# Gated FFN with integer grids on one core: last gate unit by banks, passes of the up stage spread over three engines, last product by halves

**Profiler page.** The page is one execution under the profiler, slowest core; times in us unless marked ns, Lnnn a source line. Parts: engine busy times, 40 slices in busy tenths (PEclk is TensorE's granted clock), DMA queues, the critical chain, the costliest instruction groups (busy, mean ns, idle before and its releaser), DMA issues.

```text
span 498.0 us, 6971 instructions
## 1 busy us (share of the span) xinstructions
PE 467.1 (94%) x2542; PEld 306.2 (61%) x2542; DVE 347.6 (70%) x648; ACT 278.5 (56%) x325; POOL 42.8 (9%) x51
## 2 busy tenths in 40 slices
PE   4899999998999979989999999999949999999997
PEld 3787885987488548754444444444414444588886
DVE  6464683687257754769443558999988888898874
ACT  3795241634151200528334379999977677888760
POOL 1111111242013110210000000000100000000000
PEclk9999999998999998999999999999969999999999
DMA  8920000200020020020000000000000000234432
GB/s 246 327 91 1 0 2 12 74 1 1 0 86 0 1 84 2 0 86 0 0 0 0 0 0 0 0 0 1 1 0 0 0 0 0 85 107 128 144 113 103
DMA packets 20671, 21.11 MB, mean 42 GB/s; under 512 B 826, under 2 KB 20393, under 8 KB 20649
## 3 DMA queue, kind: packets, MB, share of 16 engines
q1 hardware_dynamic: 20628, 20.82, 13.2%
q10 hardware_dynamic: 20, 0.00, 0.0%
HBM read 12.43 MB, written 8.39 MB: 42 GB/s over the span
## 4 chain that ended last, share of the span: by engine, by line
PE 56%; issue 17%; DVE 14%; ACT 10%; POOL 1%; DMA 1%; ACTq 0%; POOLq 0%; DVEq 0%
PE ps L672 11%; PE ps L647 10%; PE ps L652 5%; PE ps L495 4%; PE ps L491 4%; PE ps L474 4%; PE ps L499 4%; ACT ag L863 3%; PE ps L537 3%; ACT hid L870 3%; PE ps L454 3%; DVE hid L1279 2%; ACT gq L858 2%; PE ps L440 1%; PE ps L463 1%
## 5 line engine op out<-in xcount | busy, mean ns | idle before, releaser
L647 PE MATMUL ps<-xh,wuh 128*128 128x512 f16 x192 | 73.9, 385 | 9.3 <-DVE gq L1304 7.4
L647 PE MATMUL ps<-xh,wul 128*128 128x512 f16 x192 | 73.8, 384 | 0.0
L652 PE MATMUL ps<-xl,wuh 128*128 128x512 f16 x192 | 58.0, 384 | 0.0
L1251 DVE TENSOR_REDUCE cols<-hid x12 | 27.4, 2286 | 30.5 <-ACT hid L852 30.5
L852 ACT ACTIVATE hid<-ps 128x2048 f32 x12 | 22.5, 1875 | 34.5 <-PE ps L652 34.5
L647 PEld LDWEIGHTS ps<-xh,wuh 128*128 x192 | 19.0, 99 | 34.7 <-issue 11.2
L672 PE MATMUL ps<-wdh,oh 128*128 128x256 f16 x168 | 37.4, 273 | 0.0
L672 PE MATMUL ps<-wdl,oh 128*128 128x256 f16 x168 | 37.4, 273 | 0.0
L647 PE MATMUL ps<-xh,wgh 128*128 128x512 f16 x96 | 36.4, 379 | 0.7 <-DVE xh L1239 0.7
L647 PE MATMUL ps<-xh,wgl 128*128 128x512 f16 x96 | 36.4, 379 | 0.0
L491 PE MATMUL ps<-cw,aT 77*128 77x256 f32 x128 | 35.5, 392 | 0.9 <-ACT cols L801 0.9
(11 more groups left out here) (199 smaller groups left out, 945.9 us busy)
## 6 DMA issues: line engine op xcount, KB each, us to landing
x_scratch<-xa SPq DMA_DIRECT2D x4, 1024.0 KB, 4.4
xo<-x_scratch SPq DMA_DIRECT2D x16, 256.0 KB, 2.7
out_dram<-xo SPq DMA_DIRECT2D x15, 256.0 KB, 2.2
xa<-in_x SPq DMA_DIRECT2D x3, 1024.0 KB, 12.1
xa<-in_x SPq DMA_DIRECT2D x4, 256.0 KB, 4.7
wv<-in_L_xattn_W_qv SPq DMA_DIRECT2D x1, 1024.0 KB, 8.1
wr<-in_L_ffn_w_gate SPq DMA_DIRECT2D x1, 768.0 KB, 9.6
wr<-in_L_ffn_w_up SPq DMA_DIRECT2D x1, 768.0 KB, 11.0
```

The costliest lines, as they stand in the source:

```text
L647: pe.matmul(ps[hf][:, q, :], w_[:, d, ds(k * P, P)], xh[:, d, n], start=d == 0 and w_ is wh, stop=False)
L652: mm = pe.matmul(ps[hf][:, q, :], wh[:, d, ds(k * P, P)], xl[:, d, n], start=False, stop=d == KD - 1)
L1251: dve.tensor_reduce(gmx[:, ds(k * 2 + hf, 1)], unit(hid, k, hf), AX.X, ALU.max, apply_absolute_value=True).then_inc(gm_done, 1)
```

**Old kernel.**

| | value |
|---|---|
| time, median of 3 runs | 500.15 us (500.15 to 500.7) |
| the profiled execution: its own time, span | 500.24 us, 498.0 us |
| mean granted clock of TensorE over the span | 0.983 |
| busy: PE, DVE, ACT, POOL | 467.1, 347.6, 278.5, 42.8 us |
| TensorE's longest idle before the up product (L647), ended by VectorE's sign pass (L1304) | 7.4 us |
| matmul of L647: shortest, median, longest from 290 us on | 379, 379, 634 ns |

**Task.**

```python
def act_qdq(x):                       # qmax = 32767
    scale = jnp.maximum(jnp.max(jnp.abs(x)) / qmax, 1e-12)
    return jnp.clip(jnp.round(x / scale), -qmax - 1.0, qmax) * scale
def fixed_qdq_u16(x):
    return jnp.clip(jnp.round(x * 65536.0), 0.0, 65535.0) / 65536.0
...
x = act_qdq(x)
up = act_qdq(x @ lpbq_dequant(w_up).T)
gate = act_qdq(x @ lpbq_dequant(w_gate).T)
sig = fixed_qdq_u16(jax.nn.sigmoid(gate))
gate = act_qdq(gate * sig)
o = act_qdq(gate * up)
return o @ lpbq_dequant(w_down).T
```

**Modification.** The last gate unit is reduced to its maximum bank by bank straight from PSUM, each bank as soon as its 6 matmuls are done, and ScalarE copies it afterwards; the last unit but one is reduced from PSUM too. Only then come the scales. In the up stage the rounding of the gate is taken by VectorE for unit 0, by GpSimd for units 3, 5, 7, 9 and 11, and by ScalarE for the others. The absolute value is made from the rounded int16 gate. The rounding of the sigmoid stays with VectorE for unit 0 and the odd units, and goes to GpSimd for units 2, 4, 6, 8 and 10, each behind the product of the unit before. VectorE's maximum of up unit u now stands in front of the rounding and product of unit u, where it was the maximum of unit u + 2. The first sign pass of the product stage stands behind the scale of the gated product. The last product is made in two halves, its absolute values bank by bank. The matmuls issued only to occupy TensorE before the down product are 22 instead of 36.

```diff
--- before.py
+++ after.py
@@ -124,7 +124,7 @@
     wdl = place(a, "wdl", [P, KF, D], F16)
     a = copy_of(r_tmp)
     ag = place(a, "ag", [P, 2, HALF], I16)
-    sq = place(a, "sq", [P, HALF], U16)
+    sq = [place(a, "sq0", [P, HALF], U16), place(copy_of(r_wg), "sq1", [P, HALF], U16)]
     a = copy_of(r_tmp)
     au = place(a, "au", [P, 2, HALF], I16)
     pq = [place(a, "pq0", [P, HALF], I16), place(copy_of(r_wg), "pq1", [P, HALF], I16)]
@@ -185,7 +185,7 @@
     nm, rs, ri = col(2 * TB), col(2 * TB), col(2 * TB)
     eb = col(TB)
     ymx = col(B * NP + 1)
-    gmx, umx, pmx, omx = col(NU), col(NU), col(NU), col(NU)
+    gmx, umx, pmx, omx = col(NU + 3), col(NU), col(NU), col(NU + 1)
     c_m1, c_ngm, c_es, c_rs, c_hc = col(), col(), col(), col(), col(KD)
     c_t2 = col(2)
     c_tx, c_tf = c_t2[:, 0:1], c_t2[:, 1:2]
@@ -250,8 +250,10 @@
         loc_rdy, all_rdy, chain, scales = map(sem, ("loc_rdy", "all_rdy", "chain", "scales"))
         xqi_rdy, xh_rdy, xq_rdy, unit_ps, gm_done = map(sem, ("xqi_rdy", "xh_rdy", "xq_rdy", "unit_ps", "gm_done"))
         half_free = [sem("half0_free"), sem("half1_free")]
-        gq_rdy, ag_rdy, sig_rdy, sq_rdy, p_rdy, pq_rdy, au_rdy, o_rdy = map(
-            sem, ("gq_rdy", "ag_rdy", "sig_rdy", "sq_rdy", "p_rdy", "pq_rdy", "au_rdy", "o_rdy"))
+        gbank_ps, ubank_ps, aubank_rdy = map(sem, ("gbank_ps", "ubank_ps", "aubank_rdy"))
+        gqv_rdy, gqa_rdy, gqp_rdy, sqv_rdy, sqp_rdy = map(sem, ("gqv_rdy", "gqa_rdy", "gqp_rdy", "sqv_rdy", "sqp_rdy"))
+        ag_rdy, sig_rdy, p_rdy, pq_rdy, au_rdy, o_rdy = map(
+            sem, ("ag_rdy", "sig_rdy", "p_rdy", "pq_rdy", "au_rdy", "o_rdy"))
         oq0_rdy, oqs0_rdy, oh0_rdy, dnl_ps, finl_rdy, outl_out = map(
             sem, ("oq0_rdy", "oqs0_rdy", "oh0_rdy", "dnl_ps", "finl_rdy", "outl_out"))
         oqa_rdy, sgn_rdy, oqs_rdy, oh_rdy, os_rdy, dn_ps, fin_rdy = map(
@@ -265,13 +267,21 @@
 
             return t[:, ds(k, 1), hf * HALF:(hf + 1) * HALF].rearrange("p a n -> p (a n)")
 
+        def half_of(t, u):
+
+            return t[:, u // 2, (u % 2) * HALF:(u % 2 + 1) * HALF]
+
+        def bank_of(q):
+
+            return slice(q * CH, (q + 1) * CH)
+
         def ps_half(hf):
             return ps[hf][:].rearrange("p a n -> p (a n)")
 
         LAG = 7
         N = B * NP
         W_AT = [10, 14, 18]
-        WARM = 36
+        WARM = 22
         HC = P + D
         L = N - 1
         w_banks = [hT_bank, s_bank, a_bank]
@@ -328,7 +338,7 @@
             sp.wait_ge(x1_out, 16 * B)
 
             sp.wait_ge(unit_ps, 3 * NU)
-            sp.wait_ge(o_rdy, NU)
+            sp.wait_ge(o_rdy, NU + 1)
             for i in range(SLOTS):
                 sp.dma_start(xo[:, i], x1_v[:, 2 * i:2 * i + 2, :]).then_inc(xo_in[i], 16)
 
@@ -400,9 +410,31 @@
                         weight_n(i)
             y_std_last()
 
-            for n in range(1, 5):
+            def over_all(n):
+
                 pool.wait_ge(loc_rdy, n)
                 pool.partition_all_reduce(c_all[:, n:n + 1], c_loc[:, n:n + 1], P, RMAX).then_inc(all_rdy, 1)
+
+            def gate_int(u):
+
+                pool.tensor_scalar(half_of(gq, u), half_of(hid, u), c_cg, 1.0, ALU.mult, ALU.mult).then_inc(gqp_rdy, 1)
+
+            def sigmoid_int(u):
+
+                pool.wait_ge(sig_rdy, u + 1)
+                pool.wait_ge(p_rdy, u)
+                pool.tensor_scalar(sq[0][:], half_of(hid, u), 65536.0, 1.0, ALU.mult, ALU.mult).then_inc(sqp_rdy, 1)
+
+            over_all(1)
+            pool.wait_ge(scales, 2)
+            gate_int(3)
+            for u in range(2, NU, 2):
+                sigmoid_int(u)
+                if u + 3 < NU:
+                    pool.wait_ge(p_rdy, u + 1)
+                    gate_int(u + 3)
+            for n in range(2, 5):
+                over_all(n)
 
         @block.tensor
         def _(pe):
@@ -631,32 +663,39 @@
             pe.matmul(m_bank[:, 0:P], ones[:], diag[:], start=True, stop=True).then_inc(ym_ps, 1)
             keep_warm(9)
 
-            def hidden(wh, wl, done, passed):
-
-
-                with pe.Fori(0, KF) as k:
+            def hidden_unit(k, hf, wh, wl, done, first, bank_ps=None):
+
+                pe.wait_ge(half_free[hf], k + 1 + done)
+                for q in range(4):
+                    c = 4 * hf + q
+                    if first:
+                        pe.wait_ge(xh_rdy, c + 1)
+                    n = slice(c * CH, (c + 1) * CH)
+                    for d in range(KD):
+                        for w_ in (wh, wl):
+                            pe.matmul(ps[hf][:, q, :], w_[:, d, ds(k * P, P)], xh[:, d, n],
+                                      start=d == 0 and w_ is wh, stop=False)
+                    if first:
+                        pe.wait_ge(xq_rdy, c + 1)
+                    for d in range(KD):
+                        mm = pe.matmul(ps[hf][:, q, :], wh[:, d, ds(k * P, P)], xl[:, d, n],
+                                       start=False, stop=d == KD - 1)
+                    if bank_ps is not None and q < 3:
+                        mm.then_inc(bank_ps, 1)
+                mm.then_inc(unit_ps, 1)
+
+            def hidden(wh, wl, done, first, bank_ps):
+
+                with pe.Fori(0, KF - 1) as k:
                     for hf in range(2):
-                        pe.wait_ge(half_free[hf], k + 1 + done)
-                        for q in range(4):
-                            c = 4 * hf + q
-                            if passed == 0:
-                                pe.wait_ge(xh_rdy, c + 1)
-                            n = slice(c * CH, (c + 1) * CH)
-                            for d in range(KD):
-                                for w_ in (wh, wl):
-                                    pe.matmul(ps[hf][:, q, :], w_[:, d, ds(k * P, P)], xh[:, d, n],
-                                              start=d == 0 and w_ is wh, stop=False)
-                            if passed == 0:
-                                pe.wait_ge(xq_rdy, c + 1)
-                            for d in range(KD):
-                                mm = pe.matmul(ps[hf][:, q, :], wh[:, d, ds(k * P, P)], xl[:, d, n],
-                                               start=False, stop=d == KD - 1)
-                        mm.then_inc(unit_ps, 1)
+                        hidden_unit(k, hf, wh, wl, done, first)
+                hidden_unit(KF - 1, 0, wh, wl, done, first)
+                hidden_unit(KF - 1, 1, wh, wl, done, first, bank_ps)
 
             pe.wait_ge(wt_rdy, 9)
-            hidden(wgh, wgl, 0, 0)
-            hidden(wuh, wul, KF, 1)
-            hidden(wuh, wul, 2 * KF, 2)
+            hidden(wgh, wgl, 0, True, gbank_ps)
+            hidden(wuh, wul, KF, False, None)
+            hidden(wuh, wul, 2 * KF, False, ubank_ps)
 
             def down(c, par):
 
@@ -846,53 +885,46 @@
                 act.activation(xqi[:, c % 2], yT[:, :, c * CH:(c + 1) * CH], ACT.Copy, scale=c_ix).then_inc(xqi_rdy, 1)
 
             act.wait_ge(x1_out, 16 * B)
-            with act.Fori(0, KF) as k:
+            with act.Fori(0, KF - 1) as k:
                 for hf in range(2):
                     act.wait_ge(unit_ps, k * 2 + hf + 1)
                     act.activation(unit(hid, k, hf), ps_half(hf), ACT.Copy).then_inc(half_free[hf], 1)
-
             act.preload_act_table(ACT.Sigmoid)
+            act.wait_ge(gm_done, NU - 1)
+            act.activation(half_of(hid, NU - 2), ps_half(0), ACT.Copy).then_inc(half_free[0], 1)
+            for q in range(4):
+                act.wait_ge(gm_done, NU + q)
+                a_ = act.activation(half_of(hid, NU - 1)[:, bank_of(q)], ps[1][:, q, :], ACT.Copy)
+            a_.then_inc(half_free[1], 1)
+
             act.wait_ge(scales, 2)
 
-            def gate_int(k, hf):
-                act.activation(unit(gq, k, hf), unit(hid, k, hf), ACT.Copy, scale=c_cg).then_inc(gq_rdy, 1)
-
-            def gate_abs(k, hf):
-                ge(act, p_rdy, k * 2 + hf - 1)
-                plain(act)
-                act.activation(ag[:, hf, :], unit(hid, k, hf), ACT.Abs, scale=c_cg).then_inc(ag_rdy, 1)
-
-            def gate_sigmoid(k, hf):
-                u = k * 2 + hf
-                act.wait_ge(gq_rdy, u + 1)
-                act.wait_ge(ag_rdy, u + 1)
-                plain(act)
-                act.activation(unit(hid, k, hf), unit(gq, k, hf), ACT.Sigmoid, scale=c_sg).then_inc(sig_rdy, 1)
-
-            def up_steps(k, hf):
-                u = k * 2 + hf
-                ge(act, o_rdy, u - 1)
-                act.activation(pq[hf][:], unit(hid, k, hf), ACT.Copy, scale=c_cp).then_inc(pq_rdy, 1)
-                act.wait_ge(unit_ps, 2 * NU + u + 1)
-                plain(act)
-                act.activation(au[:, hf, :], ps_half(hf), ACT.Abs, scale=c_cu).then_inc(au_rdy, 1)
-
-
-            gate_int(0, 0)
-            gate_abs(0, 0)
-            gate_int(0, 1)
-            gate_sigmoid(0, 0)
-            gate_abs(0, 1)
-            with act.Fori(1, KF) as k:
-                gate_int(k, 0)
```

(139 more changed lines are left out.)

**Estimate beforehand.** VectorE and ScalarE, not TensorE, were taken to bound the up stage. 11.6 us up to the unit behind the sign pass and 0.6 at the end make 12.2 less, 488; with small waits 488.5 us, range 485.5 to 494.

**After the run.** The kernel now needs 2.4% less time.

The changed kernel takes 487.5 us (median of 4 runs, 486.99 to 489.41) against 500.15 us: 0.9755 of the time before, 95% interval 0.9725 to 0.9785. The profiled execution took 486.99 us, its span is 485.2 us with a mean granted clock of 0.993 (before: 498.0 us, 0.983).

What follows compares the result with a forecast made beforehand.

Steps and rivals of the forecast that it cites:

- The pace: Up stage: VectorE, at 5.8 us a unit, falls to 10.4 for two, ScalarE to about 9.6; TensorE's 10.36 sets the pace.
- GpSimd's pass: Up stage: a one-input rounding pass takes 2 us under VectorE's maximum; at 3.7 us the gain shrinks to 5 us.
- The sign pass and the clock: First sign pass near 358.8 us, not 367.35; TensorE idles 1.4 us, not 7.4; next unit ready 11.6 us earlier.
- The end: Last product made in halves: saves only 0.6 us, since the product before ends 1.3 us after the last matmul.
- 3.6 us for the gate's scale: From the last gate unit to the first rounding pass: 2.2 us expected instead of 5.79, so 3.6 less.
- its 11.2 us up to the last gated product: Up stage: earlier scale and faster pace together let the last gated product end near 356 us instead of 367.2.
- The danger that the forecast named: Before the down product: 22 filler matmuls end 2.4 us early; a low clock there would give back 3 us.

**Why the prediction was right.**

The time was forecast at 488.5 us and is 487.5, and the moments on the way, from the last gated product on, came out close. One step, what each part is worth, was wrong, and its two errors cancelled.

**The pace.** The prediction took VectorE at 5.8 us and ScalarE at three passes of 1.9 to 2.0 us a unit against TensorE's 5.18, and expected VectorE at 10.4 for two units after. It is 10.1 (304.20 to 314.29 in its timeline), and TensorE sets the pace in the second half of the stage. With GpSimd's ten passes given back VectorE needed 5.67 us in every unit, and from the gate's scale to the last gated product it took 5.5 us longer than in the changed kernel.

**GpSimd's pass.** It was estimated at 2 us from a two-input pass of 1.81 ns an element, with 3.7 us as the danger. The passes took 1.90 and 1.97 us, and each started within 0.3 us of VectorE's maximum of a PSUM unit. The first one, which began beside VectorE's product in SBUF, took 3.68 and ended 1.9 us behind that product (300.45 against 298.53), as if it had stood still until then; with the maxima two units ahead VectorE was idle at that moment, and the same pass took 1.96. The Trainium skill, GPSIMD Engine Reference, section 8 (Key points), says that GpSimd shares its SBUF interfaces with VectorE and contends with instructions in a two-port mode or with two SBUF inputs; the 3.68 beside a product of two SBUF inputs and the 1.97 under a PSUM maximum agree with it.

**The sign pass and the clock.** The sign pass is the one that frees a half of PSUM for TensorE. The prediction put it at 358.8 us and the unit behind it at 366.2, with 1.4 us of TensorE's idle left; they came at 357.80 and 365.83, and TensorE's idle of 7.4 us is gone. That the idle had cost 3.0 us more by a low clock was read from the trace before and is now shown: with three further passes of 2.2 us ahead of the sign pass TensorE idled 7.4 us again, ran at a granted clock of 0.50, and needed 8.2 us instead of 5.18 for the next unit. The down product of that kernel started 10.1 us later, 6.6 for the passes, 2.7 for the clock and 0.8 at the start of the up stage; its median was 9.7 us higher. The Trainium skill, TensorE: Matmul & The Clock Gate, Part 1, section "What's actually happening", knows two states, 1.2 and 2.4 GHz, with activity releasing the throttle; by that the 0.50 is the lower state, and the trace agrees.

**The end.** Halving the last product was put at 0.6 us because the product of the unit before sets the time. From the last unit's arrival to the down product it is 0.7 us less.

**The step that missed: which part pays.** The prediction began with 3.6 us for the gate's scale, as if in full on the path, gave the rest of its 11.2 us up to the last gated product to the pace of the stage, and did not name the order of VectorE's passes at all. The scale is made as fast as forecast, 2.1 us after the last gate unit instead of 5.8. But with the end of the gate product put back as it was, the down product started only 2.0 us later, since VectorE has the first maximum to do meanwhile. The pace gave less than was left to it: from the first gated product to the last it takes 57.9 us instead of 60.1, 2.1 us less. The largest term is one that the prediction did not have: the first product starts 8.6 us earlier. That the sum came out although it was put together otherwise is luck.

**The main cause.** The gain is the shares of GpSimd together with the order in which VectorE takes its maximum and its product of the same unit.

| kernel | median, us | last gate unit to down product, us |
|---|---|---|
| before | 500.15 | 145.0 |
| changed, but the old order and no shares for GpSimd | 499.72 | 141.8 |
| changed, but the old order | 499.35 | 142.9 |
| changed, but the old order, and GpSimd's last two passes given to VectorE and ScalarE | 495.24 | 140.3 |
| changed, but no shares for GpSimd | 495.91 | 137.2 |
| changed | 487.5 | 131.8 |

Order and shares together are worth 10 of the 13 us in the last column. By itself the order brings 4.6, and the shares nothing, or 1.5 without GpSimd's late turn that is described below; each pays in full only beside the other. (The medians come from several chips and are sure to about 1 us against each other.) The order does two things that the traces show. The first product starts at 296.3 us instead of 305.2, because it no longer stands behind the maximum of a unit that TensorE has yet to make. And one product is left behind the last maximum instead of three, which ends TensorE's wait for the sign pass and with it the low clock. The shares keep VectorE from falling behind again. Of the 11.9 us of median that putting the old order back cost, some 4 were GpSimd's turn from rounding to the reduction over partitions: its reduction began 5.94 us after its last rounding, with the input long there, and with the last two passes taken off GpSimd the kernel with the old order took 495.24 us. By the last column the turn cost 2.6, since the unit behind the sign pass was slower in that kernel. The other 3.2 us of the last column come from what remains of the change without order and shares. The last product by halves gives 0.7 of them; the rest was not taken apart.

**What stays open.** With the shares given back four of five executions took 4 us more than the profiled one, at a mean clock of 0.986 instead of 0.997. That the clock fell behind TensorE's wait of 2.7 us at the sign pass would fit but was not seen. A fall ahead of the down product could explain 1.6 of the 4, and the work before the gate's scale another 1.1, as that scale came at 288.66 in the profiled execution and at 289.75 in that of the changed kernel. The danger that the forecast named, 22 filler matmuls that leave TensorE waiting 2.4 us ahead of the down product, is real but not constant, and smaller than the 3 us that it was put at. The clock fell there in three of the seven profiles of kernels with 22 fillers, and it cost 1.6 us (the span of the kernel with the old gate end is 3.6 us longer, where its down product started 2.0 us later). With 36 fillers the kernel before had no such wait. Another number of fillers was not tried with the other changes.

**What to carry to other kernels.**

When two engines share a stage with a third that feeds them, lay out the first and the last units by hand as well as the steady pace: work that runs ahead of its partner delays the first result and leaves a tail behind the last input, and here undoing that was worth 7 us or more, the earlier scale 2. A term that is off the wait that ends last is not to be added in full; ask what the next engine would wait for instead. And start GpSimd's passes over SBUF together with VectorE's reads of PSUM, with its last pass well ahead of a reduction over partitions that somebody needs.

**What the runs showed of the hardware.**

- GpSimd needs about 6 us to turn from elementwise passes to the reduction over partitions: 5.94 us with the input long there, and 6.14 with the old gate end. The first rounding after a reduction began 6.9 to 7.75 us behind it, though its scale was there after 0.7. In the kernel after the turn is nearly covered: the last rounding ended at 347.22, the reduction's input was there at 352.26, and it began at 353.06. The Trainium skill, GPSIMD Engine Reference, section 2.1 (Instruction dispatch), states that the first call to a freshly loaded kernel pays an IRAM load of about 6 us that no instruction of the profile shows; the 5.94 us agree in size, and no run here shows what is loaded.
- The granted clock of TensorE fell to 0.50 behind waits of 5.9 and 7.4 us, and the next unit of 24 matmuls then took 8.0 to 8.3 us instead of 5.18. Behind the longer waits of 8.1 and 9.8 us it took 6.9 and 7.0, so the price does not grow with the wait. Behind 2.4 us the clock held in four profiles and fell in three.
- Where passes of GpSimd and VectorE over SBUF met, the traces look as if the one that began second stood until the other was over. One-input passes of GpSimd over 2048 elements took 1.90 us (to uint16) and 1.97 us (to int16) under a PSUM read of VectorE. Where they began beside a product or a rounding of VectorE in SBUF they took 3.68, 2.88 and 2.58 us, and each ended 1.9 us behind the end of that pass. The reduction over partitions of one column took 0.35 to 0.57 us, 1.25 and 1.30 beside a rounding, and 3.3 where it began beside a product with a rounding behind it, to the end of the rounding. And where GpSimd had begun 0.4 us earlier, VectorE's product took 3.94 us instead of 2.29.
